# A top-p threshold search whose column arithmetic moves from VectorE to GpSimd

**Profiler page.** The page is one execution under the profiler, slowest core; times in us unless marked ns, Lnnn a source line. Parts: engine busy times, 40 slices in busy tenths (PEclk is TensorE's granted clock), DMA queues, the critical chain, the costliest instruction groups (busy, mean ns, idle before and its releaser), DMA issues.

```text
span 3095.9 us, 44427 instructions
## 1 busy us (share of the span) xinstructions
PE 2590.7 (84%) x12548; PEld 2194.4 (71%) x12548; DVE 2372.7 (77%) x8568; ACT 2107.3 (68%) x1617; POOL 69.3 (2%) x102
## 2 busy tenths in 40 slices
PE   5299999999999999999649989896996898686868
PEld 3178787877777777878537777775775787575757
DVE  5578777887778787786178878788788887878883
ACT  3778777777777777774377777774775777475751
POOL 0000000000000000000000000000000000000000
PEclk9599999999999999999769999998998999898989
DMA  3022211222212222114301212121211121111111
GB/s 93 15 63 69 62 57 53 69 68 62 61 55 63 68 62 65 55 59 118 110 29 52 67 54 66 48 67 34 67 53 48 53 67 48 52 48 52 49 51 53
DMA packets 137244, 184.49 MB, mean 60 GB/s; under 512 B 14400, under 2 KB 69504, under 8 KB 136960
## 3 DMA queue, kind: packets, MB, share of 16 engines
q1 hardware_dynamic: 136960, 181.95, 19.4%
HBM read 160.92 MB, written 20.97 MB: 59 GB/s over the span
## 4 chain that ended last, share of the span: by engine, by line
PE 35%; DVE 32%; issue 15%; ACT 10%; DVEq 7%; DMA 0%; ACTq 0%; POOL 0%; SPq 0%; POOLq 0%
PE psA L453 13%; PE psR L424 10%; DVEq L607 6%; DVE cand L755 5%; ACT sink L539 5%; DVE M L843 5%; PE psT L441 3%; ACT sink L544 3%; PE psL L391 3%; PE psL L392 2%; DVE E L944 2%; DVE order L765 2%; PE psT L477 2%; DVE M L745 1%; DVE cand L770 1%
## 5 line engine op out<-in xcount | busy, mean ns | idle before, releaser
L453 PE MATMUL psA<-XA,AT 128*128 128x256 f32 x4096 | 932.0, 383 | 1.2 <-ACT AT L555 1.2
L453 PEld LDWEIGHTS psA<-XA,AT 128*128 128x128 f32 x4096 | 780.5, 192 | 114.8 <-ACT AT L555 2.2
L539 ACT ACTIVATE sink<-E,nthr 128x4096 uint8<-128x4096 f32 x192 | 712.2, 3709 | 161.6 <-DVE nthr L740 110.4
L544 ACT ACTIVATE sink<-E,nthr 128x4096 uint8<-128x4096 f32 x192 | 712.1, 3709 | 13.9
L391 PE MATMUL psL<-KH,qt 128*128 128x512 f32 x512 | 241.8, 472 | 301.1 <-DVE E L944 275.8
L424 PE MATMUL psR<-XF,adj 128*128 128x257 f32 x2048 | 477.4, 383 | 0.0
L424 PE MATMUL psR<-XA,adj 128*128 128x257 f32 x2048 | 475.2, 382 | 0.0
L944 DVE TENSOR_SCALAR_CACHE_REDUCE E<-psL 128x1024 f32<-128x1024 f32 x256 | 309.4, 1219 | 164.9 <-PE psL L392 82.3
L424 PEld LDWEIGHTS psR<-XF,adj 128*128 128x128 f32 x2048 | 387.2, 193 | 55.0
L424 PEld LDWEIGHTS psR<-XA,adj 128*128 128x128 f32 x2048 | 381.5, 191 | 51.6
L548 ACT ACTIVATE power<-bits,small 128x4 f32<-128x4 f32 x192 | 57.1, 297 | 477.1 <-DVE bits L708 477.1
(11 more groups left out here) (158 smaller groups left out, 2057.3 us busy)
## 6 DMA issues: line engine op xcount, KB each, us to landing
adj<-adj_dram SPq DMA_DIRECT2D x512, 256.0 KB, 2.9
XF<-x_dram SPq DMA_DIRECT2D x4, 1024.0 KB, 9.7
qt<-q_s SPq DMA_DIRECT2D x64, 64.0 KB, 2.0
xa_s<-xa_t SPq DMA_DIRECT2D x32, 128.0 KB, 2.9
z_s<-z_t SPq DMA_DIRECT2D x32, 128.0 KB, 1.7
XA<-xa_s SPq DMA_DIRECT2D x1, 4096.0 KB, 14.6
x_t<-x_dram SPq DMA_DIRECT2D x32, 128.0 KB, 2.1
z_t<-z_s SPq DMA_DIRECT2D x32, 128.0 KB, 2.2
```

Source lines behind the costliest of these rows:

```text
L453: last = nc.tensor.matmul(psA[:, 0:D], AT[:, jt * P:(jt + 1) * P], XA[:, jt, 0:D], start=(jt == 0), stop=(jt == NT - 1))
L539: nc.scalar.activation(sink[:], E[p][:], ACT.Relu, bias=nthr[p], accum_out=rsum[p])
L544: nc.scalar.activation(sink[:], E[p][:], ACT.Sign, bias=nthr[p], accum_out=ssum[p]).then_inc(sums_ready, 1)
```

**Timings so far.**

| what | value |
|---|---|
| measured time, median of three | 3104.71 us |
| span of the profiled execution | 3095.9 us |
| TensorE matmul busy | 2590.7 us (84%) |
| VectorE busy | 2372.7 us (77%) |
| ScalarE busy | 2107.3 us (68%) |
| GpSimd busy | 69.3 us (2%) |
| chain that ended last | PE 35%, DVE 32%, issue 15%, ACT 10%, DVEq 7% |

**Computes.**

```
h = relu(layernorm(x))                       # x: 4096 x 256
R = (adj + I) / rowsum(adj + I)              # 4096 x 4096
Xf = Xa = h;  Z = 0
for n in range(2):
    q = Xa @ W1.T @ W2.T;  k = Xa @ W3.T
    probs = softmax(q @ k.T)                 # 4096 x 4096
    keep the largest probs of each row, until those ahead sum to 0.9
    A = probs * mask / sum(probs * mask)
    Xf = R @ Xf;  Xa = A @ Xa
    Z = Z + Xf @ U1[n].T + Xa @ U2[n].T
out = x + layernorm(h + Z) * ln_g + ln_b
```

**Patch.** The fractions and the updates run on GpSimd, in a sweep of its own over the blocks; `settle()` is a drain of GpSimd, between dependent operations. ScalarE's passes take the threshold itself with scale -1 (relu(thr - E) and sign(thr - E)), so their sums are of what lies below the threshold, and the negated threshold goes. The clamp of the fractions' bits goes too; ScalarE reads the fractions' bits directly. VectorE waits once per block for the last threshold, and its list of segments is cut into four parts by plain fences. In the second step GpSimd's affine work of a block stands between the first update and the second fractions.

```diff
 # gpsimd
+            def fractions(p, g, k, margin):
+                pool.wait_ge(sums_ready, EVALS * g + k + 1)
+                G.tensor_tensor(frac[p][:, 0:3:2], ssum[p].to_broadcast([P, 2]), slope[:], ALU.mult)
+                G.tensor_scalar(w_count, ssum[p], 0.5, N / 2 - margin, ALU.mult, ALU.add)
+                settle()
+                G.tensor_scalar(frac[p][:, 0:3:2], frac[p][:, 0:3:2], 0.5, 1.0, ALU.add, ALU.mult)
+                G.tensor_scalar(w_mass, w_count, thr[p], rsum[p], ALU.mult, ALU.subtract)
+                settle()
+                G.tensor_scalar(frac[p][:, 3:4], w_mass, rtotal[p], None, ALU.mult)
+                settle()
+                G.tensor_scalar(frac[p][:, 1:2], frac[p][:, 3:4], -1.0, 1.0, ALU.mult, ALU.add).then_inc(fracs_ready, 1)
+            def update(p, g, k, last):
+                pool.wait_ge(powers_ready, EVALS * g + k + 1)
+                G.tensor_tensor(w_z, power[p][:, 0:2], power[p][:, 2:4], ALU.subtract)
+                settle()
+                G.tensor_scalar(spread[p], w_z1, w_z0, None, ALU.subtract)
+                if last:
+                    G.tensor_scalar(w_few, w_count, N - FEW, 2.0, ALU.is_gt, ALU.mult)
+                settle()
+                G.tensor_scalar(w_step, w_z1, -quantile_of(TOP_P) * math.sqrt(0.5 * RELAX), spread[p], ALU.add, ALU.mult)
+                settle()
+                G.tensor_scalar(w_step, w_step, 1.5, -0.5, ALU.min, ALU.max)
+                settle()
+                G.tensor_scalar(w_mass, w_step, 1.0, thr[p], ALU.add, ALU.mult)
+                settle()
+                if not last:
+                    G.tensor_scalar(thr[p], w_step, 1.0, w_mass, ALU.add, ALU.mult).then_inc(step_ready, 1)
+                else:
+                    G.tensor_scalar(thr[p], w_step, 1.0, w_mass, ALU.add, ALU.mult)
+                    settle()
+                    G.tensor_scalar(thr[p], thr[p], w_few, None, ALU.add).then_inc(thr_ready, 1)
...
+                if has(t, 0):
+                    fractions(par, g, 2, MARGIN)
+                    update(par, g, 2, True)
+                if has(t, -1):
+                    fractions(nxt, g + 1, 0, 0.0)
+                    update(nxt, g + 1, 0, False)
+                if n == 1 and has(t, 2):
+                    affine(t - 2)
+                if has(t, -1):
+                    fractions(nxt, g + 1, 1, 0.0)
+                    update(nxt, g + 1, 1, False)
 # scalar
-                    nc.scalar.activation(sink[:], E[p][:], ACT.Relu, bias=nthr[p], accum_out=rsum[p])
+                    nc.scalar.activation(sink[:], E[p][:], ACT.Relu, bias=thr[p], scale=-1.0, accum_out=rsum[p])
-                    nc.scalar.activation(sink[:], E[p][:], ACT.Sign, bias=nthr[p], accum_out=ssum[p]).then_inc(sums_ready, 1)
+                    nc.scalar.activation(sink[:], E[p][:], ACT.Sign, bias=thr[p], scale=-1.0, accum_out=ssum[p]).then_inc(sums_ready, 1)
-                    nc.scalar.activation(power[p], bits[p], ACT.Exp, bias=pbias,
+                    nc.scalar.activation(power[p], frac[p].bitcast(I32), ACT.Exp, bias=pbias,
 # vector
-                    fractions(p0, G, 2, MARGIN)
-                if s2:
-                    update(p0, G, 2, True)
-                if s2:
-                    fence()
+                    v.wait_ge(thr_ready, G + 1)
...
-                    segments(p0, 0, 12)
+                    segments(p0, 0, 4)
...
-                if s1:
-                    fractions(p1, G + 1, 0, 0.0)
+                if s2:
+                    segments(p0, 4, 8)
+                fence()
...
-                if s1:
-                    update(p1, G + 1, 0, False)
+                    segments(p0, 8, 12)
+                fence()
...
-                if s1:
-                    fractions(p1, G + 1, 1, 0.0, flags=s2)
-                elif s2:
+                if s2:
                     fence()
                     gather_flags()
-                if s2:
                     flag = gathered()
-                if s1:
-                    update(p1, G + 1, 1, False)
```

More of the change, by code:

```diff
@@ L120, in adj_preln_kernel @@
         rtotal = two("rtotal")
-        nrtotal = two("nrtotal")
         thr = two("thr")
-        nthr = two("nthr")
         rsum = two("rsum")
@@ L126, in adj_preln_kernel @@
         frac = two("frac", 4)
-        bits = two("bits", 4)
         power = two("power", 4)
@@ L135, in adj_preln_kernel @@
         anyf = small[:, 28:32]
-        dz = small[:, 2:4]
+        walk = sb("walk", [P, 8])
+        slope = sb("slope", [P, 2])
+        w_count, w_mass, w_z0, w_z1, w_step, w_few = [walk[:, i:i + 1] for i in range(6)]
+        w_z = walk[:, 2:4]
         mv = sb("mv", [P, NT, 2])
@@ L178, in adj_preln_kernel @@
         guess_ready = sem("guess_ready")
+        step_ready = sem("step_ready")
+        thr_ready = sem("thr_ready")
         sums_ready = sem("sums_ready")
@@ L329, in _, with settle @@
                                     pattern=[[-1, P]], channel_multiplier=1).then_inc(ident_ready, 1)
-            with pool.Fori(0, NT) as i:
+            G = nc.gpsimd
+            G.memset(slope[:, 0:1], -0.5 / N)
+            G.memset(slope[:, 1:2], 0.5 / N)
+            pool.drain()
+            def settle():
+                pool.drain()
+            def fractions(p, g, k, margin):
[9 more added lines that the diff above has]
+                G.tensor_scalar(frac[p][:, 1:2], frac[p][:, 3:4], -1.0, 1.0, ALU.mult, ALU.add).then_inc(fracs_ready, 1)
@@ L332, in _, with affine @@
+            def affine(i):
                 pool.wait_ge(y_normed, i + 1)
-                nc.gpsimd.tensor_tensor(z_t[:], x_t[:], gb[:, 1, :], ALU.add).then_inc(xb_ready, 1)
-                nc.gpsimd.tensor_tensor(y_t[:], y_t[:], gb[:, 0, :], ALU.mult).then_inc(yg_ready, 1)
+                G.tensor_tensor(z_t[:], x_t[:], gb[:, 1, :], ALU.add).then_inc(xb_ready, 1)
+                G.tensor_tensor(y_t[:], y_t[:], gb[:, 0, :], ALU.mult).then_inc(yg_ready, 1)
                 pool.wait_ge(xb_ready, i + 1)
@@ L336, in _, with body @@
                 pool.wait_ge(yg_ready, i + 1)
-                nc.gpsimd.tensor_tensor(y_t[:], y_t[:], z_t[:], ALU.add).then_inc(y_ready, 1)
+                G.tensor_tensor(y_t[:], y_t[:], z_t[:], ALU.add).then_inc(y_ready, 1)
+            def body(n, t, par, half):
+                g = n * NT + t
+                nxt = (par + 1) % 2
+                if has(t, 0):
[9 more added lines that the diff above has]
+                    update(nxt, g + 1, 1, False)
@@ L340, in _ @@
+            sweep(pool, body)
         @block.tensor
@@ L537, in relu_sum @@
                     act.drain()
-                    act.wait_ge(guess_ready, EVALS * g + k + 1)
-                    nc.scalar.activation(sink[:], E[p][:], ACT.Relu, bias=nthr[p], accum_out=rsum[p])
+                    if k == 0:
+                        act.wait_ge(guess_ready, g + 1)
+                    else:
+                        act.wait_ge(step_ready, (EVALS - 1) * g + k)
+                    nc.scalar.activation(sink[:], E[p][:], ACT.Relu, bias=thr[p], scale=-1.0, accum_out=rsum[p])
                 def sign_sum(p):
                     act.drain()
-                    nc.scalar.activation(sink[:], E[p][:], ACT.Sign, bias=nthr[p], accum_out=ssum[p]).then_inc(sums_ready, 1)
+                    nc.scalar.activation(sink[:], E[p][:], ACT.Sign, bias=thr[p], scale=-1.0, accum_out=ssum[p]).then_inc(sums_ready, 1)
                 def powers(p, g, k):
                     act.wait_ge(fracs_ready, EVALS * g + k + 1)
-                    nc.scalar.activation(power[p], bits[p], ACT.Exp, bias=pbias,
+                    nc.scalar.activation(power[p], frac[p].bitcast(I32), ACT.Exp, bias=pbias,
                                          scale=QP * math.log(2) / 2 ** 23).then_inc(powers_ready, 1)
@@ L624, in _ @@
             V.memset(one, 1.0)
-            V.memset(pbias, -127.0 * QP * math.log(2) - math.log(QS) + 0.5 * math.log(RELAX))
+            V.memset(pbias, -127.0 * QP * math.log(2) - math.log(QS) + 0.5 * math.log(0.5 * RELAX))
             V.memset(flag_a[:], 0.0)
@@ L676, in guess @@
                 V.tensor_scalar(tt, total[p], b, None, ALU.add)
+                V.reciprocal(rtotal[p], total[p])
                 fence()
@@ L680, in guess @@
                 fence()
-                V.scalar_tensor_tensor(thr[p], total[p], a, hh, ALU.mult, ALU.mult)
-                V.scalar_tensor_tensor(nthr[p], total[p], -a, hh, ALU.mult, ALU.mult).then_inc(guess_ready, 1)
-                V.reciprocal(rtotal[p], total[p])
-                fence()
[L685 to L708, removed]
+                V.scalar_tensor_tensor(thr[p], total[p], a, hh, ALU.mult, ALU.mult).then_inc(guess_ready, 1)
             def advance(p):
@@ L717, in advance @@
                 fence()
[L719 to L740, removed]
             def list_below(p, half):
@@ L852, in refine @@
                 fence()
```

(25 more changed lines are left out.)

**Outcome.** Change in run time: +2.2%.

The changed kernel takes 3172.16 us (median of four runs, 3169.76 to 3174.34) against 3106.23 us for the kernel before in the same rounds: a ratio of 1.0219, interval 1.0204 to 1.0233. It is 2.2% slower; the forecast was 2920 us.

The account below looks back on a forecast made before the run. No engine was taken as full; a ring through TensorE, VectorE, ScalarE and the threshold search set the round. Saving 2 to 4 us a round, 2.9 on average, times 64 rounds gave 185 us, so 2920 us, range 2810 to 3040 us.

Parts of the forecast that it names:

- The fractions start as soon as the sums land: In the search moved to GpSimd, fractions no longer wait for VectorE's other work; four stages cost 0.8 to 1.4 us.
- an average wait of 7.5 us a round for powers: ScalarE's wait for its three powers, 477.1 us in all, should fall from 7.5 to about 3 us a round.
- The price of a stage: Small GpSimd operation with drain: 0.2 to 0.35 us; six or seven of an update 1.2 to 2.5 us, close to VectorE's.
- The sentence on the other side: Rival: GpSimd needs 0.6 us a stage, some 31 stages take 19 us a round, kernel near 3160 us; slower 0.09.
- VectorE's relief: VectorE loses about 5 us of work a round: 2 us for each of three evaluations less 1 us of gaps.
- the last update stay ahead of the masking: A block's last update still comes before the masking, so not all of VectorE's lost work shortens the ring.
- The round of 45.0 us: Steady round per block of 128 rows, from one block's first threshold at 2036.51 to the next's at 2081.55.

**Why the forecast was wrong.**

- **The main cause.** The search's arithmetic is a link in ScalarE's serial ring (pass, sums, fractions, powers, threshold, pass), and what the move gave that ring it took back in two places. GpSimd stands still while VectorE runs a 2.35 us masking pass with two inputs in SBUF: one 0.19 us operation lasted 2.09 us beside it, and 60 operations lost 107.6 us so. And the last threshold of a block, which VectorE waits for, comes later from GpSimd (3.2 us after the powers) and holds up the next block's first threshold. With the masking pass put behind the third threshold the kernel took 3094.37 us (the kernel before 3097.62 us beside it); with the last update alone put back on VectorE 3111.16 us; with both 3050.26 us, 1.5% less than the kernel before, where the change as made was 2.2% slower.

- **"The fractions start as soon as the sums land": right, and worth less than put.** From the third Sign pass to the next Exp the gap fell from 4.44 / 4.16 us (first / second step) to 2.31 us, 2 us a round, 127 us in all, since GpSimd does not wait for VectorE's eviction of logits, and since that eviction comes earlier: the masking pass ahead of it no longer waits for the update. With the pass put behind the threshold again the gap is 3.41 / 3.20 us, so only about half of the 127 us is the fractions' own. In the first evaluation VectorE had already been there on time: the gap from its Sign pass to the next Relu pass went from 4.71 / 3.92 us to 4.83 / 4.86. The forecast took an average wait of 7.5 us a round for powers and let it fall to about 3; it fell to 379.2 / 64 = 5.9, and even with both repairs only to 279.1 / 64 = 4.4.

- **The price of a stage was put too low.** The forecast had 0.2 to 0.35 us for a small operation with its drain, and counted the fractions' four stages at 0.8 to 1.4 us. An operation with constants takes 0.19 us and 0.17 us pass until the next; with one column as a scalar it takes 0.26 to 0.29 us, with two 0.38; and two of the four stages hold two operations, which run one after the other, and take 0.61 and 0.74 us. From Sign pass to powers are 2.1 us, and from the powers through the six stages of an update to the next pass 2.7. Three more stages in two updates of each block made the kernel 140 to 147 us slower, 0.37 us a stage, so there this price counts in full. ScalarE's waits for the second and third thresholds doubled, from 110.4 to 222.3 us, where the forecast had nothing.

- **The standstill was named, and given a small chance.** The sentence on the other side had GpSimd's operations "behind VectorE's 2.3 us masking passes" and 3160 us. The kernel ended there, though not by 0.6 us a stage everywhere: most stages run at 0.36 to 0.46 us, and the loss of 1.7 to 1.9 us sits in the second evaluation of a round, where the second masking pass had run after the update as long as both were VectorE's. Freed of the update, VectorE started the pass just when GpSimd began. So the figure of 3160 us was in part luck. The kernel before showed the sign of the standstill. In the second step GpSimd's 128x256 operations run beside VectorE's two-input operations, one of which has this line there (shortest, median, longest in ns):

```profile
L792 DVE SCALAR_TENSOR_TENSOR spare<-before,target,order x65: 258/262/585, 138.9 to 3037.4; 128x40 f32<-128x40 f32 x65
```

  The longest is more than twice the median: the 30 of the 65 that overlap with a GpSimd operation take 0.58 us, and no other takes more than 0.3. The Trainium skill's "GPSIMD Engine Reference", section 1 (Specifications), says that GpSimd's SBUF interfaces are shared with VectorE, with contention for VectorE's instructions with two SBUF inputs among others. The traces agree, 2.09 us against 0.19 beside such a pass, and no delay beside the one-input eviction.

- **VectorE's relief was counted as time.** The forecast had VectorE lose about 5 us of work a round and the round 2 to 4 us, 2.9 on the average; VectorE lost 382.7 / 64 = 6.0 us of busy time, and spent it waiting: 447.7 us for the last threshold alone. No part of the ring got shorter by it except where VectorE had been late to the fractions. The forecast let the last update stay ahead of the masking, but did not follow it one step further: the next block's first threshold is behind that masking in VectorE's order, so the gap after Exp grew from 1.26 / 1.26 to 2.96 / 2.35 us, 89 us in all.

- **The round of 45.0 us was one of the long ones.** The forecast took 45.0 us for the steady round. In the first step of the kernel before, 16 of 28 rounds take about 40.9 us and 12 take 43.7 to 47.6, and the mean is 42.53. With both repairs the short rounds still take 40.7 us and the mean is 42.12, so as far as was tried the move had 0.4 us a round to give there, and in the second step 1.5 (43.34 to 41.87), not 2.9.

- **What remains open.** It is not shown what makes these rounds long. In those rounds VectorE starts to evict the logits 3.3 to 3.6 us after its last operation, with no wait that the profile shows. The kernel before has this row of waits:

```profile
DVE E L944 <- issue: 80.6, 24, 3.6
```

  In the changed kernel it is 81.0 us in 25 rounds, with both repairs 83.0 us in 27. The loop over the blocks takes two of them in each turn, so it may be the turn; no run shows it. In such a round of the run with both repairs TensorE, which had stood 3.2 us for that eviction, then makes logits at 0.63 us a product in place of 0.39; from 451.80 to 455.20 its mean granted clock is 0.56 of full speed, so most of that time it is at the lower of its two levels, 1.2 GHz. In the changed kernel the gap before Exp is 2.31 us in all rounds all the same; with both repairs Exp waits 106.0 us for the row maximum, in place of 47.8. Whether another place for the masking pass would give that back was not tried.

**What to carry to other kernels.**

When small dependent work moves to an idle engine, add up the latency of its chain on the ring that sets the time, stage for stage, and not the busy time that the old engine loses. Look at which operations the old engine will now run at the same moment: where it read two tensors in SBUF, GpSimd here waited for the end of it. An update that the old engine would only wait for is best left there.

**What the runs showed of the hardware.**

- GpSimd's operations on 128x1 and 128x2 that started 0.05 us or more after a 2.35 us VectorE pass with two SBUF inputs (L861) all ended 0.05 to 0.25 us after that pass, up to 2.35 us in place of 0.19, whatever the operation; the 33 that started earlier were not held up. None that ran beside VectorE's evictions from PSUM or its MAX8 operations, which have one input, was held up.
- The time of a 128x1 GpSimd operation rose with the columns it takes as scalars: 0.19 to 0.23 us with constants, 0.26 to 0.29 with one column, 0.38 with two; with a drain between them, 0.16 to 0.18 us passed before the next.
- The other way round, VectorE's 128x40 two-input operation took 0.58 us beside GpSimd's 128x256 sums and products, where its median is 0.26.
